# The first three blocks of image 1: where the gram product and the products of the chain stand in the order of work

## The edit

In blocks 16, 17 and 18 a new list of events is used. The gram product of a block is made one block later, between the keys and the second transposes; that of block 18 is made in block 19. The products of the chain that followed a block's gram product (numbers 2 and 5) stand behind the first transposes of the next block, and number 8 in block 19. The moments of blocks 16 and 17 move from block 18 to block 19. The maximum is taken earlier, before the fold in the middle of the block. The waits on the shared bank are changed to match.

```diff
--- before.py
+++ after.py
@@ -178,6 +178,35 @@
     return out
 
 
+def second_step_blocks():
+
+
+    out = []
+
+    def chain(n):
+        out.extend([("chain", 0, n), ("fold", 0, n + 1)])
+
+    for b in range(LAG):
+        s = BLOCKS + b
+        out += [("turn", s, 0), ("evict", s, 0)]
+        chain(max(0, 3 * b - 1))
+        out += [("key", s + 1), ("key_high", s + 2), ("stat", 2, 2 * b + 1), ("load_stat", BLOCKS + 2 * b + 3), ("max", s + 1)]
+        if b:
+            chain(3 * b)
+            out += [("gram", s - 1), ("add_gram", s - 1)]
+        else:
+            for at in moment_events(1, 0):
+                out += [("cov", *at), ("add_cov", *at), ("second", 0)]
+        out += [("turn", s, 1), ("load", s + RING), ("evict", s, 1)]
+        chain(3 * b + 1)
+        out += [("exp", s + 1), ("key_low", s + 2)]
+        out += [("split_high", s), ("split_low", s)] if b < LAG - 1 else []
+        out += stat_events(1, b)
+        out += FIRST_TILE.get((1, b), [])
+    out.append(("root", 0))
+    return out
+
+
 def step_events(q):
 
 
@@ -205,7 +234,9 @@
 
     if q == 0:
         return first_step_events()
-    for b in range(BLOCKS):
+    if q == 1:
+        out += second_step_blocks()
+    for b in range(LAG if q == 1 else 0, BLOCKS):
         s = BLOCKS * q + b
         first_unit = UNITS_PER_BLOCK * (s - BLOCKS - LAG)
         chained, composes = b < LAG, b == LAG
@@ -214,14 +245,19 @@
             out.extend(unit_events(first_unit + n) if first_unit >= 0 else [])
 
         out += [("turn", s, 0)]
+        if composes and q == 1:
+            for at in moment_events(1, LAG - 1):
+                out += [("cov", *at), ("add_cov", *at)]
         if composes:
             out.extend(compose_events(p, (0, 1, 2)))
         out += [("key", s + 1)] if s + 1 < ALL_BLOCKS else []
         out += [("evict", s, 0)]
         out += [("key_high", s + 2)] if s + 2 < ALL_BLOCKS else []
+        if composes and q == 1:
+            out += [("gram", s - 1), ("add_gram", s - 1), ("split_high", s - 1), ("split_low", s - 1)]
+            chain(CHAIN - 1)
         if chained:
             chain(3 * b)
-            out += [("stat", 2, 2 * b + 1), ("load_stat", BLOCKS + 2 * b + 3)] if q == 1 else []
         if q + 1 < IMAGES:
             out += {13: [("mean", q + 1), ("deviation", q + 1)], 14: [("variance", q + 1), ("eps", q + 1)]}.get(b, [])
         if not composes:
@@ -706,7 +742,9 @@
                 if s:
                     pe.wait_ge(gram_added, s)
                     pe.wait_ge(cov_added, moments_before(q, b))
-                if q and b < LAG:
+                if q == 1 and b < LAG:
+                    pe.wait_ge(*((chain_in, 5), (chain_in, 8), (var1_ready, 1))[b])
+                elif q and b < LAG:
                     pe.wait_ge(*((chain_in, CHAIN * (q - 1) + 3), (chain_in, CHAIN * (q - 1) + 6), (var1_ready, q))[b])
                 if q and b == LAG:
                     pe.wait_ge(tap_sums_ready, q)
@@ -734,6 +772,8 @@
                     pe.wait_ge(chain_in, CHAIN * q + 2)
                 elif follower == 14 and q and q + 1 < IMAGES:
                     pe.wait_ge(var_eps_ready, q + 2)
+                elif q == 1 and follower == LAG - 1:
+                    pe.wait_ge(var1_ready, 1)
                 elif follower <= LAG:
                     pe.wait_ge(*(None, (chain_in, CHAIN * (q - 1) + 5), (chain_in, CHAIN * (q - 1) + 8),
                                  (tap_sums_ready, q))[follower])
@@ -756,9 +796,11 @@
 
                 if p + 1 == IMAGES:
                     pe.wait_ge(cov_added, groups_until(IMAGES))
+                elif p == 0 and n in (4, 7):
+                    pe.wait_ge(gram_added, BLOCKS + n // 3)
                 elif n % 3 == 1:
                     pe.wait_ge(cov_added, moments_before(p + 1, n // 3))
-                elif n % 3 == 2:
+                elif n % 3 == 2 and (p or n == CHAIN - 1):
                     pe.wait_ge(gram_added, BLOCKS * (p + 1) + n // 3 + 1)
                 if n == 0:
                     last = pe.transpose(mat_ps, gram[:, 1:GRAM], ident[:, :])
```

## What the kernel has to compute

```python
x = x + _L0_conv_ref(_gn(x), w_qkv, w_out, b_out)   # linear attention: softmax of the keys over all pixels
x = x + _L1_conv_ref(_gn(x), weight)                # 3x3 convolution, 128 to 128 channels, zero padding

qkv = jnp.einsum('bchw,oc->bohw', x, w_qkv)          # 4 heads of 32
k = jax.nn.softmax(k, axis=-1)
context = jnp.einsum('bhdn,bhen->bhde', k, v)
out = jnp.einsum('bhde,bhdn->bhen', context, q)
y = jnp.einsum('bchw,oc->bohw', out, w_out) + b_out[None, :, None, None]
```

## The kernel as it stood

| | |
|---|---|
| median of 3 runs | 1724.09 us (1724.0 to 1724.94) |
| profiled execution | 1727.95 us, span 1726.2 us |
| TensorE busy over the span | 1694.0 us (98%) |
| VectorE, ScalarE busy | 1514.2 us (88%), 1257.6 us (73%) |
| 137 to 175 us | TensorE busy 29.45 of 38 us (8.22 + 3.39 + 5.06 + 4.79 + 7.99) |
| 175 to 190, 190 to 220 us | TensorE busy 15.00 and 30.00 us, that is all of it |
| granted TensorE clock, 152 to 159, 159 to 164, 164 to 175 us | 0.59, 0.55, 0.94 |
| first transposes of block 16, of block 19 | start at 136.89 and 174.58 us |
| the last product of the chain (18 columns) | 172.17 to 174.58 us |
| a gram product at full clock; four transposes | 2.02 us; 0.60 us |
| a statistics pair on ScalarE; on VectorE | 2.4 us; 1.28 us |

### One profiled run, no edit

One profiled execution on the slowest core, in us unless ns is written; L12 is line 12 of the kernel. 1 busy time (PEld: TensorE's weight loads), 2 busy tenths in 40 slices (PEclk: granted clock), 3 DMA queues, 4 the chain that ended last, 5 costly groups with the idle time before them and its releaser, 6 DMA issues.

```text
span 1726.2 us, 27557 instructions
## 1 busy us (share of the span) xinstructions
PE 1694.0 (98%) x9852; PEld 1436.2 (83%) x9852; DVE 1514.2 (88%) x2233; ACT 1257.6 (73%) x2022; POOL 78.3 (5%) x93
## 2 busy tenths in 40 slices
PE   7998999999999999999999999999999999999998
PEld 6786888888888888888888888888888888888665
DVE  5866799988999988998989989898898898898897
ACT  2566777878888788887888888887887666664332
POOL 1000000100000000000000000000000000000000
PEclk8998999999999999999999999999999999999999
DMA  7744378657767657766667747766666655555686
GB/s 298 233 145 138 121 218 248 206 176 226 212 209 223 201 187 237 214 208 192 209 213 217 225 153 247 217 212 196 188 223 191 189 145 170 171 171 150 180 234 168
DMA packets 68724, 343.62 MB, mean 199 GB/s; under 512 B 7664, under 2 KB 12016, under 8 KB 44272
## 3 DMA queue, kind: packets, MB, share of 16 engines
q1 hardware_dynamic: 58944, 275.60, 45.4%
q0 software_dynamic: 9072, 66.06, 19.2%
q10 hardware_dynamic: 576, 0.20, 0.0%
HBM read 207.62 MB, written 133.17 MB: 197 GB/s over the span
## 4 chain that ended last, share of the span: by engine, by line
PE 91%; DVE 5%; DMA 1%; issue 1%; ACT 1%; SPq 1%; POOL 0%; DVEq 0%; ACTq 0%; POOLq 0%
PE conv_ps L615 14%; PE conv_ps L617 14%; PE conv_ps L616 14%; PE gram_ps L721 12%; PE gram_ps L745 7%; PE wide_ps L698 6%; PE wide_ps L691 6%; PE wide_ps L615 3%; PE wide_ps L617 3%; PE wide_ps L616 3%; PE conv_ps L663 2%; PE wide_ps L681 2%; PE gram_ps L750 1%; PE conv_ps L629 1%; DMA et<-in_x 1%
## 5 line engine op out<-in xcount | busy, mean ns | idle before, releaser
L615 PE MATMUL conv_ps<-win_hi,wc_hi 128*128 128x512 f32 x1104 | 465.7, 422 | 0.0
L617 PE MATMUL conv_ps<-win_hi,wc_lo 128*128 128x512 f32 x1104 | 441.7, 400 | 0.0
L616 PE MATMUL conv_ps<-win_lo,wc_hi 128*128 128x512 f32 x1104 | 441.4, 400 | 0.0
L888 ACT ACTIVATE xt<-wide_ps 128x512 f32<-128x512 f32 x256 | 152.2, 595 | 208.9 <-PE wide_ps L691 207.9
L721 PEld LDWEIGHTS gram_ps<-xt,et 128*128 128x128 f32 x2048 | 248.7, 192 | 13.2 <-issue 2.9
L721 PE MATMUL gram_ps<-xt,et 128*128 128x129 f32 x2048 | 251.6, 275 | 2.4 <-ACT et L891 2.0
L617 PEld LDWEIGHTS conv_ps<-win_hi,wc_lo 128*128 128x128 f32 x1104 | 209.0, 189 | 53.5
L615 PEld LDWEIGHTS conv_ps<-win_hi,wc_hi 128*128 128x128 f32 x1104 | 208.9, 189 | 42.4 <-issue 1.9
L616 PEld LDWEIGHTS conv_ps<-win_lo,wc_hi 128*128 128x128 f32 x1104 | 209.0, 189 | 42.0 <-issue 1.9
L923 ACT ACTIVATE win_hi<-points 128x1024 fp32r<-128x1024 f32 x184 | 195.7, 1063 | 44.2 <-DVE points L1262 35.0
L1267 DVE TENSOR_TENSOR win_lo<-points,win_hi 128x1024 fp32r<-128x1024 f32 x184 | 224.1, 1218 | 3.7 <-ACT win_hi L923 3.7
(11 more groups left out here) (186 smaller groups left out, 2586.3 us busy)
## 6 DMA issues: line engine op xcount, KB each, us to landing
x_ring<-in_x SPq DMA_DIRECT2D x128, 512.0 KB, 4.9
out<-far_sum SPq DMA_DIRECT2D x63, 1024.0 KB, 4.1
out<-stage POOLq DMA_DIRECT2D x63, 1024.0 KB, 11.7
x_pair<-in_x SPq DMA_DIRECT2D x114, 512.0 KB, 5.6
x_tile<-in_x SPq DMA_DIRECT2D x48, 1152.0 KB, 5.6
x_tile<-in_x SPq DMA_DIRECT2D x16, 1088.0 KB, 5.0
x_tile<-in_x SPq DMA_DIRECT2D x4, 512.0 KB, 12.5
points<-in_x SPq DMA_DIRECT2D x3, 512.0 KB, 9.9
```

What stands on the lines that cost most here:

```text
L615: pe.matmul(ps_out, w_hi, m_hi, start=start, stop=False)
L616: pe.matmul(ps_out, w_hi, m_lo, start=False, stop=False)
L617: return pe.matmul(ps_out, w_lo, m_hi, start=False, stop=stop)
L888: act.activation(xt[:, s % 2, SUB * h:SUB * (h + 1), 1:GRAM], xt_ps.rearrange("n (s c) -> n s c", c=CH), ACT.Identity).then_inc(xt_ready, 1)
```

## Timing with the edit

| | before | after |
|---|---|---|
| median | 1724.05 us (4 runs, 1723.29 to 1724.94) | 1737.14 us (4 runs, 1735.34 to 1741.43) |
| profiled execution, its span | 1727.95 us, 1726.2 us | 1736.79 us, 1735.0 us |

A forecast was written before the change was run, and what follows sets the result against it. Before the composing the kernel was taken to run at the latency of a loop through ScalarE and VectorE, afterwards at gapless TensorE; 7.1 us later start plus 2.0 and 2.4 gave +11.5, so 1735.6 us, range 1729.5 to 1741.

The forecast's parts named there:

- The change is worth what it does to the start of the composing, plus the work behind it: From 175 us TensorE has no gap: the shift of the composing's start plus TensorE work put behind it, +11.5 us.
- The fold of product 2 ends behind the low part: VectorE, block 17: the fold waits for the first window's low part, about 6.8 us after the exponential, ending near 151.6.
- A block then takes 14.4 to 17 us: Blocks 17 and 18: 6.8 us to the low part's end plus a new tail, say 15.8 a block; two 31.6, before 24.2.
- the two cases: Late gram product ahead of the second transposes: 2.0 us, or 3.8 at the low clock.
- What follows the low part: Tail of a block: fold, statistics, maximum, next fold, late gram product, second transposes and evictions in series, 7.5 to 10.3 us.
- The composing starts 7.1 us later: Blocks 17 and 18 take 31.6 against 24.2 us, then 7.1 against 6.8 to the composing; first exponential 0.6 earlier.
- The moments (176.51 to 178.66 us) cost nothing: Moments of blocks 16 and 17, moved to block 19: they move into a wait and cost nothing.
- the 7.1 us put from the exponential of block 19 to the composing: Stretch from the last of the exponentials to the composing: 7.1 us against 6.8 before.
- The gram product of block 18 and product 8 cost 4.4 us behind the composing's start: TensorE work moved behind the composing's start, which stood before it: 2.0 and 2.4 us.
- the sum of 11.5 us: Whole kernel: the later composing plus the two products behind it, +11.5 us; slower had chance 0.88.
- The other side, 4 us faster: VectorE not held by the window, gaps and low clock of 152 to 164 us partly filled: 1720 us; faster 0.07.
- TensorE's clock: Blocks 17 and 18: late gram product 2.0 us, or 3.8 at the low clock; given no chance of its own.

## Looking back

### Why the prediction was right

The main cause of the measured 13.1 us (1724.05 to 1737.14) is that the change lengthens, in each of the blocks 17 and 18, a loop of waits through all three engines. A fold is the work of VectorE that makes the operand of the next of the chain's nine small products. The fold of product 2 (and of product 5) moved behind the low part of a window of the first tile, which waits for ScalarE; and the gram product, which waits for the fold of product 3 (or 6), moved ahead of the second transposes, whose eviction the next exponential waits for. The two blocks took 31.9 us instead of 24.2. The rest of the loss stands behind them: the gram product of block 18 and product 8 now run after the start of the composing, and the stretch from there to the gram product of block 19 took 5.7 us more. The root, which the composing waits for, moved behind the low part of the third window; that kept TensorE waiting for 3.26 us ahead of the composing, so that the time from the exponential of block 19 to the composing stayed at 7.0 us (6.8 before) although product 8 had left it.

What shows it: with the low parts alone moved behind the added gram product (and the last one behind the root), and everything else as in the changed kernel, the kernel took 1724.23 us, all of the loss back. The two blocks then took 7.1 us less than in the changed kernel, the way from there to the composing 3.4 us less, and the part behind its start 3.2 us less. With the gram product alone put behind the second transposes the kernel took 1728.21 us, and with both 1722.24 us.

Point by point:

- *The change is worth what it does to the start of the composing, plus the work behind it, since TensorE has no gap after that.* It held, but for a wait of 0.5 us and a stretch at the lower clock behind the composing's start, named below. From the gram product of block 19 to the end of the sums of the last image the traces have 1386.66 us before and 1386.75 after.
- *The fold of product 2 ends behind the low part, and the low part ends 6.8 us after the exponential.* Measured 149.80 against 143.05 us, 6.75 us. The Trainium skill, "PSUM — Partial Sum Buffer", section "Engine vs sequencer instructions", says that "ScalarE/VectorE/GpSimdE queues are strict FIFO". The trace agrees: product 2 was done at 145.1 us, and its fold began at 149.73, right behind the low part.
- *A block then takes 14.4 to 17 us, two of them 31.6.* Measured 15.5 and 16.4 us, together 31.9, against 24.2 before. Both late gram products took 3.78 us, so the low clock came in both blocks; the estimate stood between the two cases. What follows the low part was put at 7.5 to 10.3 us and took 8.8 and 9.6 us. Its terms as they were listed add up to 5.9 to 9.3 us only, as the evictions ahead of the exponential had no number; they took 1.0 and 1.3 us.
- *The composing starts 7.1 us later.* From the exponential of block 17 to the composing it is 38.87 against 30.99 us, 7.9 more, and that exponential came 0.8 us earlier in the block's own time (7.20 against 8.00 us after the exponentials of block 16 began to be transposed): 7.1 us. The moments (176.51 to 178.66 us) cost nothing, as was said: behind them TensorE still waits 3.26 us for the root. That the root had moved behind the low part of the third window was not said, but the 7.1 us put from the exponential of block 19 to the composing hold it (measured 6.98).
- *The gram product of block 18 and product 8 cost 4.4 us behind the composing's start.* This term was mis-sized. From the start of the composing to the gram product of block 19 it was 18.17 against 12.50 us, 5.7 more. The two products themselves took 1.95 and 2.0 us, with a wait of 0.5 between, close to what was said. What the term left out is what follows them: the last three compositions behind product 8 took 3.6 us instead of 1.95, at a granted clock of 0.56, while the first three and the keys took 0.6 us less than before. That is why the sum of 11.5 us came out at 12.8 in the trace; the medians have 13.1. With that gram product alone moved back ahead of the composing, the kernel took 1734.77 us, 2.4 less, a difference near the scatter of 4 runs each (1733.31 to 1736.75, 1735.34 to 1741.43).
- *The other side, 4 us faster, wanted folds that the window doesn't hold.* With the low parts moved the folds were not held, and the kernel was still no faster than before (ratio 0.9996, 0.9985 to 1.0008). Only with the gram product moved as well was it faster, by 1.8 us of the medians (ratio 0.9986, 0.9977 to 0.9996).

The strongest rival for the size was TensorE's clock. In the changed kernel TensorE did nothing from 147 to 150 us and ran at a granted clock of 0.50, its lower level of 1.2 GHz, from 153 to 156.4 us. The Trainium skill, "TensorE: Matmul & The Clock Gate", section "What's actually happening", says that the array runs at 1.2 GHz by default and that activity releases it to 2.4; the trace agrees, since with added products in the gaps of blocks 17 and 18 the clock stayed at 1.00 there and the same gram product took 2.02 us instead of 3.78. But the kernel then still took 1733.59 us: the clock of these two blocks is worth 3.6 of the 13.1 us. The clock behind them was not put to that test, as the wait ahead of the composing was not filled and the compositions still ran at 0.58 and 0.60. The changed kernel took 18.17 us there, and 15.00 with the low parts moved and the composing at 1.00; so about 3 us more may be the clock's, an estimate from these two traces, and not all of it is loss, as the first compositions ran at 0.50 in the kernel before too. With both shares at least about half of the loss is left to the waits, and the waits cause the gaps; the share of each was not separated further.

### What to carry to other kernels

When every engine walks one common list, an event that moves to fill a gap on one engine also moves behind other events on the others. Look on each engine at what the moved event now stands behind, and whether that waits for a third engine: here 1.2 us of VectorE work that nobody needed soon held a 0.3 us fold that everybody needed. A product put ahead of transposes to fill a gap joins the path if it waits itself; close the loop from one exponential to the next by hand, add its links up, and compare that with what it was.

### What the runs showed that was not expected

Two cuts of one loop nearly added up within the blocks (7.1 and 10.6 us, together 14.7) and not behind them: with both, the chain of small products set the start of the composing, 7.4 us after the exponential of block 19, where the low parts alone had brought it to 3.6 us. Within the blocks ScalarE's own work was then near the limit, with blocks of 8.3 and 8.9 us.

Small products can cost more than their own time through what follows them. In the changed kernel the granted clock was 1.00 from 185.3 to 191.2 us and 0.56 from 191.2 to 194.9, right behind the 18 one-column products of product 8, and three compositions took 3.6 us. With the gram product of block 18 moved back, the same one-column products were followed by a clock of 1.00, and the three compositions took 2.0 us. So these products alone don't bring the clock down. The low clock behind them came in the two kernels in which TensorE waited 3.26 us for the root (the changed one, and the one with the idle time of blocks 17 and 18 filled, 0.60), and not in the four others, where that wait was 2.08, 0.82, 0.45 us or none; but it came in the kernel before too, with a wait of 1.66 us ahead of product 8: the transposes behind it took 1.06 to 1.09 us instead of 0.60. Which part of what TensorE did before decides wasn't tried.
